# A conditioned S5 block with feed-forward: prefix first, vectors in strips, second half of the tokens inside the feed-forward

**Profiler page.** The page is one execution under the profiler, slowest core; times in us unless marked ns, Lnnn a source line. Parts: engine busy times, 40 slices in busy tenths (PEclk is TensorE's granted clock), DMA queues, the critical chain, the costliest instruction groups (busy, mean ns, idle before and its releaser), DMA issues.

```text
span 172.0 us, 1978 instructions; the slowest of 8 cores (170.1 to 172.0 us)
## 1 busy us (share of the span) xinstructions
PE 137.6 (80%) x676; PEld 108.2 (63%) x676; DVE 105.1 (61%) x240; ACT 70.2 (41%) x145; POOL 69.1 (40%) x88
## 2 busy tenths in 40 slices
PE   0015799999108963999995999999999999999990
PEld 0015348758103733598982888888888888898970
DVE  1578997976999898649999366543232051026123
ACT  5754935774400001376773155442624222122210
POOL 2078019899536980527438033203300940000002
PEclk9999699999975996599998799999999999999999
DMA  6899999999999992000000000000000000001103
GB/s 87 256 335 312 360 310 331 356 339 333 347 353 324 326 346 75 2 4 0 0 0 0 4 0 0 0 0 0 4 0 0 0 0 0 4 0 61 61 0 122
DMA packets 5049, 21.71 MB, mean 126 GB/s; under 512 B 688, under 2 KB 1072, under 8 KB 2992
## 3 DMA queue, kind: packets, MB, share of 16 engines
q1 hardware_dynamic: 5040, 21.60, 38.5%
HBM read 20.55 MB, written 1.05 MB: 126 GB/s over the span
## 4 chain that ended last, share of the span: by engine, by line
PE 50%; DVE 28%; DMA 8%; POOL 6%; SPq 3%; issue 2%; ACT 1%; POOLq 0%
PE bank L510 15%; PE bank L511 14%; PE bank L512 14%; DMA prefix<-h_prefix 8%; PE bank L593 5%; DVE mod_w L853 4%; DVE newton L856 3%; DVE w_lo L841 2%; DVE y L853 1%; DVE x L856 1%; DVE x L841 1%; DVE sin L841 1%; DVE stats L1066 1%; PE bank L600 1%; DVE y L841 1%
## 5 line engine op out<-in xcount | busy, mean ns | idle before, releaser
L841 DVE TENSOR_TENSOR h_lo<-bank,h_hi 128x256 fp32r<-128x256 f32 (+1 forms) x23 | 12.1, 525 | 49.0 <-ACT h_hi L685 49.0
L510 PE MATMUL bank<-u_hi,w_hi 128*128 128x256 f32 (+1 forms) x92 | 31.8, 345 | 2.1 <-DVE u_lo L841 2.1
L378 POOL TENSOR_TENSOR w_lo<-w_raw,w_hi 128x512 fp32r<-128x512 f32 (+1 forms) x13 | 21.8, 1681 | 28.2 <-ACT w_hi L685 28.2
L511 PE MATMUL bank<-u_lo,w_hi 128*128 128x256 f32 (+1 forms) x92 | 30.7, 334 | 0.0
L512 PE MATMUL bank<-u_hi,w_lo 128*128 128x256 f32 (+1 forms) x92 | 30.5, 331 | 0.0
L510 PE MATMUL bank<-w_hi,h_hi 128*128 128x512 f32 x64 | 25.1, 392 | 0.0
L511 PE MATMUL bank<-w_lo,h_hi 128*128 128x512 f32 x64 | 25.1, 392 | 0.0
L512 PE MATMUL bank<-w_hi,h_lo 128*128 128x512 f32 x64 | 24.9, 389 | 0.0
L853 DVE SCALAR_TENSOR_TENSOR mod_w<-mod_w,cond_row 128x512 f32<-128x512 f32 x24 | 22.8, 983 | 1.1 <-DMA mod_w<-h_mod 1.0
L685 ACT ACTIVATE h_hi<-bank 128x256 fp32r<-128x256 f32 (+1 forms) x23 | 10.8, 468 | 30.2 <-PE bank L512 30.1
L802 ACT ACTIVATE bank<-bank,small 128x256 f32<-128x256 f32 (+1 forms) x23 | 12.2, 531 | 24.7 <-PE bank L512 24.7
(11 more groups left out here) (132 smaller groups left out, 211.9 us busy)
## 6 DMA issues: line engine op xcount, KB each, us to landing
mod_w<-h_mod SPq DMA_DIRECT2D x8, 1024.0 KB, 19.7
w_raw<-h_w SPq DMA_DIRECT2D x8, 1024.0 KB, 28.3
x<-h_x SPq DMA_DIRECT2D x4, 256.0 KB, 4.9
prefix<-h_prefix SPq DMA_DIRECT2D x4, 256.0 KB, 13.9
out_y<-x SPq DMA_DIRECT2D x3, 256.0 KB, 2.1
b_raw<-h_b SPq DMA_DIRECT2D x1, 512.0 KB, 13.6
c_gated<-h_c SPq DMA_DIRECT2D x1, 512.0 KB, 19.2
cond_row<-h_cond_row SPq DMA_DIRECT2D x1, 256.0 KB, 6.4
```

What stands on the lines that cost most here:

```text
L378: return nc.gpsimd.tensor_tensor(o, a, b, ALU.subtract)
L510: nc.tensor.matmul(dst, w_hi, v_hi, start=first, stop=False)
L511: nc.tensor.matmul(dst, w_hi, v_lo, start=False, stop=False)
L841: return nc.vector.tensor_tensor(o, a, b, op)
```

**Old kernel.**

| | us |
|---|---|
| kernel, median of 3 runs | 181.79 |
| span of the profiled execution (slowest core) | 172.0 |
| TensorE busy | 137.6 (80%) |
| VectorE busy | 105.1 (61%) |
| ScalarE busy | 70.2 (41%) |
| GpSimd busy | 69.1 (40%) |
| DMA: 21.71 MB, mean over the span | 126 GB/s |

**Computes.**

```python
mod = t @ Wm + bm                                  # t: (4, 512), six vectors of 512
shift_a, scale_a, gate_a, shift_ff, scale_ff, gate_ff = jnp.split(mod, 6, axis=-1)
y_mod = _ln(y) * (1 + scale_a[:, None]) + shift_a[:, None]
a_y = _s5(y_mod, ...)                              # complex linear recurrence, 128 states, over 1024 tokens
y = y + gate_a[:, None] * a_y
scale_c, shift_c = jnp.split(t @ Wc + bc, 2, axis=-1)
y_norm = _ln(y) * (1 + scale_c[:, None]) + shift_c[:, None]
y_mod = y_norm * (1 + scale_ff[:, None]) + shift_ff[:, None]
h = jax.nn.gelu(y_mod @ W1 + b1)                   # W1: 512 x 2048
return y + gate_ff[:, None] * (h @ W2 + b2)        # W2: 2048 x 512

# _s5: x[t] = Lam_bar * x[t-1] + B_bar u[t];  out = 2 Re(C x) + D_diag * u
```

**Change tried.** The prefix and A1 are loaded first, own tokens after B. All vectors but GF are made on TensorE: `cond` is repeated over 32 columns, and each product writes a strip of 32 partitions, four strips to a bank, which are then turned. Tables of cos and sin cover a half (256) and are continued for the prefix. C is scaled before a turn instead of through a wide gate row; the skip is a scaled `v` turned by the unit matrix. Rotation, scan, skip and C products of the second half move into feed-forward steps; `ALONE` grows from 7 to 14. GF is loaded late, made on VectorE in steps 14 to 17, and its row comes through DRAM. The last two steps run tile by tile. A first piece of W1 is loaded ahead of SF, the other three of its group behind it.

```diff
-ALONE = 7
+ALONE = 14
+FF_MODS = (F1, A2, S2, SF)
+LN_MODS = (A1, S1)
+ON_TENSOR = (*LN_MODS, GA, *FF_MODS)
+STRIP = 32
-FINE = 32
-COARSE = TOK // FINE
+FINE = 16
+COARSE = HTOK // FINE
@@ block.sync
             for i in range(TILES):
-                sp.dma_start(x[:, i], x_in[i]).then_inc(x_loaded[i], 16)
-            sp.dma_start(cond_row[:], cond_row_in).then_inc(cond_row_loaded, 16)
+                sp.dma_start(prefix[:, i], prefix_in[i]).then_inc(prefix_loaded[i], 16)
+            sp.dma_start(cond[:], cond_in).then_inc(cond_loaded, 16)
             load_mod(A1)
-            load_mod(S1)
             sp.dma_start(b_raw[:], b_in).then_inc(b_loaded, 16)
             for i in range(TILES):
-                sp.dma_start(prefix[:, i], prefix_in[i]).then_inc(prefix_loaded[i], 16)
-            sp.dma_start(cond[:], cond_in).then_inc(cond_loaded, 16)
+                sp.dma_start(x[:, i], x_in[i]).then_inc(x_loaded[i], 16)
+            load_mod(S1)
             load_mod(GA)
-            load_mod(SF)
-            sp.dma_start(c_gated[:], c_in).then_inc(c_loaded, 16)
-            for c in (S2, F1, A2, GF):
+            sp.dma_start(c_nat[:], c_in).then_inc(c_loaded, 16)
+            for c in FF_MODS[:-1]:
                 load_mod(c)
-            load_w1(0)
-            sp.wait_ge(mod_dve, SUMMED[S1])
+            sp.dma_start(w1_raw[0][:, :, 0:P], w1_in[0, :, :, 0:P]).then_inc(w1_first_loaded, 16)
+            load_mod(FF_MODS[-1])
+            sp.dma_start(w1_raw[0][:, :, P:TOK], w1_in[0, :, :, P:TOK]).then_inc(w1_loaded[0], 16)
+            sp.wait_ge(a1_rows_done, 2)
             load_w2(0)
             load_w1(1)
+            sp.wait_ge(s1_rows_done, 1)
             load_w2(1)
             load_w1(2)
@@ gate row through DRAM
+            sp.wait_ge(ff_col_ready, 1)
+            sp.dma_start(gate_row, params(GF)).then_inc(ff_col_stored, 16)
+            sp.wait_ge(ff_col_stored, 16)
+            sp.dma_start(ff_row[:], gate_row.rearrange("p k -> (p k)").unsqueeze(0).to_broadcast([P, D]))\
+                .then_inc(ff_row_ready, 16)
@@ block.tensor
+            for n in range(BEFORE_DATA):                      # BEFORE_DATA = 56
+                nc.tensor.transpose(bank[A1_BANKS[0][1]][:, tile(n % KD)], unit, unit)
...
+            def ff_modulations():
+                for c in FF_MODS:
+                    pe.wait_ge(mod_loaded[c], 16)
+                for k in range(KD):
+                    for j, c in enumerate(FF_MODS):
+                        strip = slice(j * STRIP, (j + 1) * STRIP)
+                        last = nc.tensor.matmul(bank[FF_ROW_BANK][strip, :], cond[:, k], mod_w[:, c, k * D:(k + 1) * D],
                                                 start=(k == 0), stop=(k == KD - 1))
+                last.then_inc(ff_rows_done, 1)
...
-            pe.wait_ge(rotated_in, 1)
-            modulation(F1, bank[COL_BANK], first_blocks)
             for i in range(HTILES):
                 skip_product(i)
+            own_b_product(1, 1, range(0, KD // 2))
+            pe.wait_ge(c_ready, 2)
+            pe.wait_ge(states_ready, 1)
             for i in range(HTILES):
-                c_product(i)
-            modulation(F1, bank[COL_BANK], other_blocks)
-            for i in range(HTILES, TILES):
-                skip_product(i)
-            c_product(HTILES)
+                c_product(i, 0)
+                pe.wait_ge(minus_im_ready, 1)
+                c_product(i, 1)
+            pe.wait_ge(rotated_in, 1)
+            ff_modulations()
+            own_b_product(1, 1, range(KD // 2, KD - 1))
+            ff_turn()
             for i in range(HTILES):
                 turn_y(i)
-            for i in range(HTILES + 1, TILES):
-                c_product(i)
...
+            for step in range(LAG):
+                w1_high(step)
+            for step in range(LAG):
+                w1_low(step)
+            for i in range(HTILES, TILES):
+                skip_product(i)
+            for step in range(LAG, STEPS):
...
+                w2_products(step - LAG)
+                if step == C_SECOND_AT:                       # 6
+                    for i in range(HTILES, TILES):
+                        c_product(i, 0)
+                    for i in range(HTILES, TILES):
+                        c_product(i, 1)
@@ block.vector, inside the loop over steps
+                if step == STATES_SECOND_AT:                  # 0; imag at 1, sum at 2, recur at 3, states at 4 and 5
+                    rotate_real(1)
...
+                if step == INPUT_SECOND_AT:                   # 11
                     ff_input(1)
```

More of the change, by code:

```diff
@@ L412, in _ @@
             ts(whole, n, c(6))
[L413 to L416, removed]
+            add(turns, turns, whole).then_inc(turns_ready, 1)
             pool.wait_ge(series_ready, 1)
[L418 to L431, removed]
             pool.wait_ge(radius_ready, 1)
-            ts(c(11), cos[:, 0:1], RADIUS, 1.0, ALU.mult, ALU.subtract)
-            tt(c(12), sin[:, 0:1], RADIUS, ALU.mult)
+            pool.wait_ge(inverse_ready, 1)
+            side(nc.gpsimd.tensor_scalar(c(11), first_cos, RADIUS, 1.0, ALU.mult, ALU.subtract))
+            then(mul(c(12), first_sin, RADIUS))
             side(mul(c(13), c(11), re))
@@ new lines, in _ @@
+            add(sin[:], sin[:], part_s[:]).then_inc(angle_tables_ready, 1)
+            pool.wait_ge(near_table_ready, 2)
+            side(nc.gpsimd.tensor_scalar(c(29), SPAN_C, 1.0, None, ALU.add, ALU.bypass))
+            side(mul(c(30), SPAN_S, NEAR_S))
+            then(add(NEAR_C, NEAR_C, second_core))
+            side(mul(c(31), SPAN_S, NEAR_C))
+            side(mul(c(32), c(29), NEAR_C))
+            then(mul(c(33), c(29), NEAR_S))
+            side(sub(SUM_C, c(32), c(30)))
+            then(add(c(34), c(33), c(31)))
@@ L528, in b_product, with a1_rows @@
                 last.then_inc(done, 1)
-            def modulation(c, dst, blocks):
-                pe.wait_ge(mod_loaded[c], 16)
-                for m in blocks:
-                    for k in range(KD):
-                        last = nc.tensor.matmul(dst[:, m:m + 1],
-                                                mod_w[:, c, k * D + m * P:k * D + (m + 1) * P], cond[:, k:k + 1],
+            def a1_rows(n):
+                pe.wait_ge(mod_loaded[A1], 16)
+                for k in range(KD):
+                    strip = slice(k * STRIP, (k + 1) * STRIP)
+                    at = k * D + n * HTOK
+                    last = nc.tensor.matmul(bank[A1_BANKS[n][0]][strip, 0:HTOK], cond[:, k], mod_w[:, A1, at:at + HTOK],
+                                            start=True, stop=True)
+                last.then_inc(a1_rows_done, 1)
@@ L572, in _ @@
-            pe.wait_ge(skip_ready, 1)
-            b_product(1, PRE_B, pre_u, pre_u_ready, pre_b_done)
+            for n in range(BEFORE_DATA):
+                nc.tensor.transpose(bank[A1_BANKS[0][1]][:, tile(n % KD)], unit, unit)
+            pe.wait_ge(cond_loaded, 16)
+            for n, i in enumerate(PRE_ON_VECTOR):
+                pe.wait_ge(pre_late_normed, n + 1)
+                turn(pre_bank, prefix, i, pre_turned)
+            for n in range(2):
+                a1_rows(n)
+            pe.wait_ge(pre_normed, 1)
@@ new lines, in _ @@
+            turn(pre_bank, prefix, 0, pre_turned)
+            a1_turn(0)
+            pe.wait_ge(pre_normed, 2)
+            for k in range(KD):
+                nc.tensor.transpose(pre_bank(k)[:, tile(1)], prefix[:, 1, tile(k)], unit).then_inc(pre_last_turned, 1)
+            a1_turn(1)
+            pe.wait_ge(b_loaded, 16)
+            for k in range(KD):
+                pre_b_products(k)
+            pe.wait_ge(pre_u_ready, KD)
+            mod_rows(S1, S1_BANKS[0], s1_rows_done)
+            pe.wait_ge(a1_ready, 2)
@@ new lines, in turn_x @@
+            def turn_x(i):
+                for k in range(KD):
+                    last = nc.tensor.transpose(x_turned_chunk(i // HTILES, k)[:, tile(i % HTILES)], y[:, i, tile(k)], unit)
+                last.then_inc(x_turned, 1)
+            for n, i in enumerate(X_ON_VECTOR):
+                pe.wait_ge(x_late_normed, n + 1)
+                turn_x(i)
+            pe.wait_ge(s1_rows_copied, 1)
+            turn_rows(S1_BANKS[1], s1_cols_turned)
+            for n, i in enumerate(X_ON_SCALAR):
+                pe.wait_ge(x_normed, n + 1)
+                turn_x(i)
@@ new lines, in _ @@
+            mod_rows(GA, GATE_BANKS[0], gate_rows_done)
+            own_b_product(0, 0)
+            pe.wait_ge(gate_rows_copied, 1)
+            pe.wait_ge(s1_ready, 2)
+            turn_rows(GATE_BANKS[1], gate_cols_turned)
+            own_b_product(0, 1)
+            own_b_product(1, 0)
+            pe.wait_ge(skip_ready, 1)
+            for k in range(KD):
+                pe.wait_ge(c_scaled, k + 1)
+                for part in range(2):
+                    last = nc.tensor.transpose(bank[C_BANK + part][:, tile(k)], c_nat[:, k, part], unit)
@@ L671, in _ @@
```

(128 more changed lines are left out.)

702 lines of the change are left out of this document (381 added, 321 removed).

**Outcome.** Faster: a run takes 8.8% less time than it did.

| | before | after |
|---|---|---|
| kernel, median us | 181.89 (181.51 to 182.34, 4 runs) | 165.89 (165.69 to 166.25, 4 runs) |
| span of the profiled execution, slowest core | 172.0 | 164.4 |
| mean granted clock, median of a die | 0.95 and 0.94 | 0.835 and 0.835 |
| TensorE busy | 137.6 (80%) | 155.3 (94%) |
| VectorE busy | 105.1 (61%) | 92.7 (56%) |

The ratio is 0.912 (95% interval 0.908 to 0.917): 16.0 us less. The spans differ by only 7.6.

What follows compares the result with a forecast made beforehand. TensorE alone was taken to set the end from the feed-forward's start: 57 + 98 = 155, tail 4.5, span about 160 to 162, plus two us for slipped hand-overs. Predicted time 172 us, 80% between 166 and 180.

Steps and rivals of the forecast that it cites:

- The prefix in front, twelve us earlier: Load queue at the kernel's start: the prefix takes the place of the first four tiles, there at 9.2 us, not 21.1.
- The start near 57 us: Start of the feed-forward: near 57 us instead of 72.5, 15 us earlier, if the 16 strip products overlap or hide.
- its first term: Ahead of the first C product: TensorE's work is about 30 us from 13 on, with the hand-overs to 44.
- the overlap as a condition for the 16 later ones: Before the feed-forward: its vectors' 16 strip products must overlap, or hide behind VectorE's norm, for the start near 57.
- The feed-forward of 98 us: Feed-forward: 89 us of steps, 6 of second-half skip, C products and turns, about 3 of waits: 98 us.
- The half step of 2.8 us: Inside the feed-forward: a half step, with products over 256 columns at 0.36 us, takes 2.8 us; a full one 5.4.
- its 3 us of waits: Inside the feed-forward: about 3 us of waits, counted within its 98 us.
- 28 half steps cost 1 us more than 14 half and 9 full ones: Feed-forward steps: 28 half and 2 full ones take 89 us, where 14 half and 9 full ones took 88.
- The two us for slipped hand-overs: Whole kernel: two us added to the span of about 160 to 162 for hand-overs that slip.
- From span to time: End of the sum: from a span of about 160 to 162, plus two us, to the predicted 172 us.
- The way to the other side: Strips and first half steps: no overlap, start at 66, 11 us more in half steps, 187 us; slower had 0.08.
- slow first half steps: First 14 half steps of the feed-forward: paced by ScalarE and VectorE at 3.6 us instead of 2.8, 11 us more.

**Why the prediction was off, and where the time went.**

Measured: 181.89 to 165.89 us. Predicted: 172, between 166 and 180, so the direction was right and the gain, 10 us, too small against 16.

**What carried the gain.** The main cause is the earlier start of the feed-forward, 51.8 instead of 71.4 us at the clock of the timed executions, and TensorE works from there to the end without a rest. At equal clock the two kernels compare like this (start of the first W1 product by the chain of waits, last W2 pass, span of the slowest core, us):

| granted clock in the feed-forward | kernel | start | last pass ends | span |
|---|---|---|---|---|
| 0.81 | before | 71.4 | 175.5 | 179.6 |
| 0.81 | after | 51.8 | 160.2 | 164.4 |
| 0.98 | before | 72.5 | 166.9 | 172.0 |
| 1.0 | after | 47.9 | 142.6 | 148.3 |

At 0.81 the start comes 19.6 us earlier, the feed-forward is 4.3 longer (108.4 against 104.1), the tail is alike: 15.2 of span, 16.0 of time. At full clock it is 24.6 earlier and 0.3 longer: 23.7 of span, and 174.2 to 150.3 us in time. The difference of 4.3 and 0.3 has its cause in the kernel before: at full clock TensorE waits there 2.1 us for the second half's input and then makes eight passes in 3.8 us instead of 1.9 at a granted clock of 0.50, 4.0 us in all, and at 0.81 it does neither. The chain of waits of before at the lower clock, slowest core, has the start and the end:

```profile
68.82 2.63 PE bank L593 x4
71.44 0.13 PE bank L510
```

```profile
175.17 0.28 PE bank L512
```

A part of the start is TensorE's clock. In the kernel before, TensorE rests from 44 to 52 and from 63 to 67 us, its granted clock falls to the lower level, 0.50, in each rest, and the products behind run at it (the core with the span of 172.0; busy us and count of TensorE, its weight loads, VectorE, ScalarE and GpSimd, then granted clock, DMA share, GB/s):

```profile
50.00:58.00 8.00, 5.59 (x12) 2.63 (x13) 7.33 (x14) 0.00 (x0) 6.42 (x8) 0.63 1.00 338
...
64.00:70.00 6.00, 2.87 (x10) 2.35 (x11) 4.80 (x23) 1.43 (x3) 0.00 (x0) 0.68 0.29 89
```

Four C products take 5.41 us there and 3.89 in the changed kernel at full clock, the eight turns of y 1.97 and 1.11, and the last two C products 3.41, where two take 1.9: an estimate of some 4 of the 24.6 us. The changed kernel has no such rest.

Of the parts of the change that were taken out one at a time, the order of the loads is the largest: with own tokens loaded first and the prefix late, all else as changed, the kernel took 164.0 us instead of 150.3 (one execution), of which 2.3 are TensorE's lower clock behind the longer rest. Eight of VectorE's multiply-and-sum passes put back cost 5.15 us (165.96 to 171.11), about 3 by TensorE's wait for VectorE and about 2 by its clock of 0.50 behind the wait. The strips written at once instead of in line are worth 5.1 us (155.5 to 150.3, one execution), the turns that TensorE makes before its data 1.95 (152.29 to 150.34). The second half's states inside the feed-forward are worth 2.0 us (167.96 to 165.96): they free the start by 5.8 us and lengthen the feed-forward by 4.2. Each is a worth in the finished kernel, the first, third and fourth with the two kernels on different chips; they need not add up to the whole. The shorter tables, C scaled before the turn, and the late GF were not taken out one at a time.

**The prefix in front, twelve us earlier: held.** The forecast was that the prefix would land where the first four tiles of the queue did. It lands at 8.8 instead of 21.1.

**The start near 57 us: too late by 9 at the clock the terms were taken from (47.9), by 5 at the lower one. This is the first step that failed.** What failed is its first term, TensorE's work up to the first C product, put at 30 us with a product of 512 columns at 0.9, and the first C product at 44. It began at 37.0, and TensorE was busy for 23.7 of the 25 us before it. The vectors before it are strips too. At 0.9 a product, A1, S1 and GA would take 3 x 4 x 0.9 = 10.8 us; each took 1.07 us for its four (A1's in eight halves), 3.2 in all, since four neighbouring strips overlap. The 7.6 us between them are about the 7.0 by which the first C product came early. The prediction gave the overlap as a condition for the 16 later ones and did not say it for this term. From there on it had 13 us to the start, and it took 10.9.

```profile
12.97 1.07 PE L582 MATMUL bank<-mod_w,cond 128*32 128x256 f32 x16
...
23.23 1.07 PE L572 MATMUL bank<-mod_w,cond 128*32 128x512 f32 x8
```

(Timeline of TensorE at full clock: A1 and S1; GA, at 26.97, takes 1.07 too. Two records to a product.) The Trainium skill, "TensorE: Matmul & The Clock Gate", section "Measured speedup vs the span model", gives 2.38x for three column strips of 32 by 512. This case agrees in kind: the 16 feed-forward products took 8.80 us strip after strip and 3.64 four abreast, 2.4x. Strip after strip is not one by one here: two of them overlapped for most of it, at 0.43 us a record; one by one the 32 records would take some 13.8 us, an estimate from that spacing.

**The feed-forward of 98 us: between.** It takes 94.7 at full clock, where its terms belong, and 108.4 at 0.81. The half step of 2.8 us held: in the changed kernel at full clock the chain returns every 2.82 us. Without its 3 us of waits the forecast is 95, and TensorE has none inside at full clock. That 28 half steps cost 1 us more than 14 half and 9 full ones is not shown apart: in the kernel before, 14 pieces alone instead of 7 made it 1.5 us faster, because a wait of 2.1 us for the second half's input and the half-speed passes behind it (3.8 us instead of 1.9) went away, against 1.4 us of new waits. The two us for slipped hand-overs did not come either.

**From span to time: the second step that failed.** The sum ended at a span of 160 to 164 and the text at 172 us. The 10 us between were not given as a term or a reason; they are what lay between the table's 172.0 and 181.8 before. They are not outside the span. They are a lower clock: profiled again, the kernel before showed cores of 179.6 us at 0.823 and of 169.1 at 0.960 in one execution of 181.4 us. A time is the slowest span and 1.8 us, 166.3 beside 164.4 and 150.1 beside 148.3. Against the timed run the errors partly cancel: the start was 5.2 us too late, the added constant 8 too large and the hand-overs 2 too many, while the feed-forward at a granted 0.81 took 10.4 more than the 98 from rows at 1.0. With the right constant the text would have said 162 to 166, near the measured 165.9, and by luck. At the clock of its rows, the kernel takes 150.3, 22 us below the forecast.

**The way to the other side did not open.** It had the strips one by one, a start at 66 instead of 57, slow first half steps, and 187 us; its terms (66, 98, 11 and a tail of 4.5, with the same 10 to the time) give 190. The strips overlapped, and even strip after strip they cost 5.2 us more. The first half steps with rotation and scan on VectorE are not slower at 0.81: TensorE stays busy from 53 us to the end. At full clock VectorE stands in the chain between 52 and 68 us, but TensorE waits for nothing there.

**What to carry to other kernels.**

Ahead of a stretch that one engine fills without a rest, moving its start is worth most: the order of the loads decided 13.7 us here, more than any other part that was taken out. Look for TensorE's rests in the trace and price the products behind them too: after a rest four products took 5.4 instead of 3.9 us, and two waits of 1.4 and 1.0 us in front of them brought some 2 us more than themselves. Compare a time only with spans at the same granted clock, and price TensorE's work at the clock of the executions that are timed. Between span and time there were 1.8 us in every execution here; 10 us between them meant that the trace came from another clock. Price products into neighbouring strips by the group of four, not one by one.

**What the runs showed of the hardware.**

The granted clock of TensorE in dense work has, besides full speed, a value of 0.81, which is neither 1.2 nor 2.4 GHz. In the changed kernel it came between 20 and 21 us and stayed to the end on all eight cores in two sets of runs (165.9 and 166.0 us), and did not come in a third, on another chip (150.3), with the same program. It comes to cores in pairs. In one execution of the kernel before, cores 4 and 5 had a mean of 0.93 and 0.96 while six others had 0.82 to 0.84; with the second half's states put back ahead of the feed-forward, cores 0 and 1 kept 1.00 and 0.99 and took 151 to 152 us, beside 165 to 166 on the six others at 0.83. In all 15 executions in which some cores had it and some not, 0 and 1, 2 and 3, 4 and 5, 6 and 7 went together. A pass over 512 columns takes 0.23 us at 1.0 and 0.26 at 0.81. The fall in the result's run of the changed kernel, by stretches of 1 us (busy us and count of TensorE, its weight loads, VectorE, ScalarE and GpSimd, then granted clock, DMA share, GB/s):

```profile
20.00:21.00 1.00, 1.00 (x4) 0.47 (x3) 0.93 (x6) 0.00 (x0) 1.00 (x3) 0.96 1.09 352
21.00:22.00 1.00, 1.00 (x3) 0.44 (x2) 0.93 (x3) 0.00 (x0) 0.92 (x2) 0.81 0.90 307
```

The Trainium skill, "TensorE: Matmul & The Clock Gate", section "Seeing it yourself", has a peak-current limit of 13/16 of the clock once three cores of a die run dense products. The value agrees with the 0.81 here. That all eight cores kept 0.99 to 1.0 through 95 us of dense products in another set of runs differs from it; the measurement decides. What makes the one or the other is open, as no run here set it.

The lower of the two levels, 0.50 in the row, came in rests of TensorE: in the kernel before from 49 to 55 us, where the rest lasted from 44 to 52, and with the prefix loaded late from 16 to 29 us, where the rest lasted from 10 to 23.5. With eight passes put back on VectorE it came at 0.81 too, from 39 to 46 us, around two waits of 1.4 and 1.0 us, on three of eight cores in full and on a fourth in part; the cores with it were 1 to 3 us longer than those without.

A record of a product with 32 columns by 512 took 0.43 us to the next in its strip at full clock, as one with 128 columns did. What the strips gain is that four, or two, run at once.
